# Four mask bytes at a time through the transposes of layer 0: a four-layer graph attention kernel on one core

## The chip, the core and the metric

The kernel runs on one core of a Trainium2 chip. The metric is the time of one execution on the device in microseconds, as the median over several runs; lower is better. A core has five engines that work side by side and meet only at semaphores: TensorE (PE in the profile; PEld is its loading of stationary operands), VectorE (DVE), ScalarE (ACT), GpSimd (POOL) and SyncE (SP, which here only starts transfers). 16 DMA engines move data.

## The reference: what is computed

There are 8192 nodes with 128 features each (`x`) and an 8192 x 8192 adjacency matrix `adj` of int32 zeros and ones. Four layers follow each other; each is an attention over the neighbours, a residual and a layer norm:

```python
e = leaky_relu(h1 + h2.T)
attention = softmax(where(adj > 0, e, NEG_BIG), axis=1)
x = layernorm(x + attention @ h)
```

Layer 0 works on `h = x` itself. Layers 1 to 3 multiply by a weight matrix first, layer 1 has no leaky ReLU, and layer 3 puts an ELU on the result. All four use the same `adj`.

## The kernel before

**Superblocks and parts.** The rows of `adj` are done in 16 superblocks `s` of 512 rows (4 tiles `t` of 128), its columns in 4 parts `m` of 2048. The kernel holds the mask turned over: on the partitions lie the neighbours `j` (the columns of `adj`), along a partition the rows `i`, since TensorE sums over partitions. A part has 16 blocks of 128 neighbours, which are worked off two at a time in 8 steps `c`, with `b` = 0 and 1 for the two blocks of a step.

**Where the mask comes from.** Only layer 0 reads `adj` (256 MB). `load_piece` on SP (L255) brings one piece of 128 rows x 2048 columns, 1 MB of int32, per tile and part. VectorE (`compare_piece`, L807) makes bytes of tiles 0 to 2, ScalarE (`sign_piece`, L432) those of tile 3. TensorE turns the bytes over (`turn_piece`, L629): two neighbouring bytes are read as one bfloat16 of 16 bits, so that a piece is 1024 columns wide and takes 8 transposes of 128 x 128 into one PSUM bank. ScalarE (`keep_piece`, L446) copies the bank as 1024 16-bit words to the part's place in `mask`. When all four tiles of a part are kept, SP saves the part to DRAM (`mask_scratch`, L283); layers 1 to 3 read it from there (L296) and turn nothing.

Two bytes that travel in one word end in one partition. So a pair of neighbouring columns of `adj`, that is, of nodes, lies in one partition, and everything that is indexed by node is dealt out in pairs as well:

```python
x_v = x.rearrange("(c p b) d -> p c (b d)", p=P, b=2)
adj_v = adj.rearrange("(s h p b) (m j) -> s h b m p j", h=2, p=P, b=2, m=PARTS)
pairs = mask[:, :, :].rearrange("p m (t c i b) -> p m t c i b", t=TILES, c=CHUNKS, b=2)
bytes16 = bytes_in[:, :, :].bitcast(BF16)
```

**What uses the mask.** In every layer VectorE makes the weights of a step from the mask (`step`, L926): one SCALAR_TENSOR_TENSOR of 128 x 512 per block in layers 0, 2 and 3 (L940: the larger of a row and a column factor, times the mask byte), one conversion in layer 1 (L937). The bytes of one block stand two bytes apart. In layer 0 TensorE multiplies each 128 x 128 tile of these weights with the node values `y` (L721), 8 matmuls per step. Each is a float32 matmul of 129 columns, which the trace shows as two records, so a step is 16 records. Up to 8 steps of VectorE's weights may lie ready (`RING`).

**Order of the work around the change.** It is written out by hand. On TensorE, `superblock0` (L703) puts one `turn_piece` of the next part behind each of the steps `c` = 0 to 3, so 16 turns in a superblock, 256 in the layer. `spread_w` (L671) follows the last step of part 2, two matmuls with zeros (L710) open each superblock. VectorE waits at the start of each part until all four tiles of it are kept, compares the pieces of the next part within the first three steps, and does the finishing of the superblock before (`tail`, L944, with the layer norm's sums) within part 1. The middle superblocks run in a hardware loop of two superblocks an iteration, 7 iterations.

**Around it.** At the start SP loads `x` into `X` (L267, four transfers of 1 MB), ACT loads the small inputs, POOL makes two identity matrices, one float32 and one bfloat16 (L309 to L315), and VectorE scores the nodes. At the end `normalise` writes each superblock's rows out (L558).

Of the kernel before, what the change touches and what calls it, by code (L numbers as in the profile page):

```python
# [6 lines left out]
P = 128  # L7
D = 128
TILES = 4
W = TILES * P  # L10
CHUNKS = 8
PB = 2 * CHUNKS
PCOLS = PB * P
RING = 8
LAYERS = 4
AHEAD = 1
SLOPE = [0.01, None, 0.2, 0.2]
# [6 lines left out]
ALU = mybir.AluOpType  # L24
ACT = mybir.ActivationFunctionType
AX = mybir.AxisListType
F32 = mybir.dt.float32
F32R = mybir.dt.float32r
BF16 = mybir.dt.bfloat16
# [15 lines left out]
def gat4(nc, x, adj, a0, w1, b1, a1, w2, b2, a2, w3, a3, out):  # L45
    N = x.shape[0]
    NB = N // P
    S = NB // TILES
    PARTS = NB // PB
# [4 lines left out]
    with ExitStack() as ctx:  # L54
        def sb(name, shape, dt, stack=ctx):
            return stack.enter_context(nc.sbuf_tensor(name, shape, dt))
# [4 lines left out]
        X = sb("X", [P, NB, D], F32)  # L61
        w_rows = sb("w_rows", [P, 2, W], F32)
        mask = sb("mask", [P, PARTS, TILES * PCOLS], U8)
        ident = sb("ident", [P, P], F32)
        ident16 = sb("ident16", [P, P], BF16)
        ones = sb("ones", [P, P], F32)
        zeros = sb("zeros", [P, W], BF16)
        Wl = {1: sb("W1", [P, D], F32), 2: sb("W2", [P, D], F32), 3: sb("W3", [P, D], F32)}
# [34 lines left out]
        Xnew = sb("Xnew", [P, TILES, D], F32)  # L103
# [3 lines left out]
        with ExitStack() as stack:  # L107
# [7 lines left out]
            adj_in = sb("adj_in", [P, TILES, PCOLS], I32, stack)  # L115
            bytes_in = sb("bytes_in", [P, TILES, PCOLS], U8, stack)
# [24 lines left out]
        ident_zeroed = sem("ident_zeroed")  # L141
# [61 lines left out]
        act_waited = sem("act_waited")  # L203
        sp_waited = sem("sp_waited")

        x_v = x.rearrange("(c p b) d -> p c (b d)", p=P, b=2)
        out_v = out.rearrange("(s h p b) d -> s p h (b d)", h=2, p=P, b=2)
        adj_v = adj.rearrange("(s h p b) (m j) -> s h b m p j", h=2, p=P, b=2, m=PARTS)
        words = mask[:, :, :].bitcast(I32)
        halves = mask[:, :, :].rearrange("p m (t w) -> p m t w", t=TILES).bitcast(U16)  # L210
        pairs = mask[:, :, :].rearrange("p m (t c i b) -> p m t c i b", t=TILES, c=CHUNKS, b=2)
        bytes16 = bytes_in[:, :, :].bitcast(BF16)

        def sums0(slot):

# [37 lines left out]
        @block.sync  # L253
        def _(sp):
            def load_piece(s, m, t):  # L255
                g = s * PARTS + m
                if not (isinstance(g, int) and g == 0):

                    if t == TILES - 1:
                        sp.wait_ge(piece_signed, g)  # L260
                    else:
                        sp.wait_ge(piece_compared, (g - 1) * (TILES - 1) + t + 1)
                sp.dma_start(adj_in[:, t, :], adj_v[s, t // 2, t % 2, m]).then_inc(adj_loaded[t], 16)

            xq = NB // 2 // 4
            for k in range(4):
                sp.dma_start(X[:, 2 * xq * k:2 * xq * (k + 1), :].rearrange("p (c b) d -> p c (b d)", b=2),  # L267
                             x_v[:, xq * k:xq * (k + 1), :]).then_inc(x_loaded[k], 16)
            for t in range(TILES):
                load_piece(0, 0, t)  # L270

            def superblock0(s, last):
                for m in range(PARTS):
                    for t in range(TILES):
                        if m + 1 < PARTS:
                            load_piece(s, m + 1, t)
                        elif not last:
                            load_piece(s + 1, 0, t)

                    sp.wait_ge(piece_kept, TILES * (s * PARTS + m + 1))  # L280

                    sp.sem_inc(sp_waited, 1)
                    sp.dma_start(scratch[s, m].bitcast(I32), words[:, m, :]).then_inc(mask_saved[m], 16)  # L283

            with sp.Fori(0, S - 1) as s:
                superblock0(s, False)
            superblock0(S - 1, True)

            def load_part(l, s, m):

                if l == 1 or (l == 2 and isinstance(s, int)):
                    sp.wait_ge(pair_made, ((l * S + s - 1) * PARTS + m + 1) * CHUNKS)
                else:
                    sp.wait_ge(split_made, split_count(l, s - 1, CHUNKS * (m + 1)))
                sp.sem_inc(sp_waited, 1)
                sp.dma_start(words[:, m, :], scratch[s, m].bitcast(I32)).then_inc(mask_loaded[m], 16)  # L296

            for l in range(1, LAYERS):
                for m in range(PARTS):

                    sp.wait_ge(mask_saved[m], 16 * S)
                    load_part(l, 0, m)
                with sp.Fori(1, S) as s:
                    for m in range(PARTS):
                        load_part(l, s, m)

        @block.gpsimd
        def _(pool):
            nc.gpsimd.memset(ident[:, :], 0.0).then_inc(ident_zeroed, 1)  # L309
            nc.gpsimd.memset(ident16[:, :], 0.0).then_inc(ident_zeroed, 1)  # L310
            nc.gpsimd.memset(power[:, :], -0.5).then_inc(ident_zeroed, 1)
            pool.wait_ge(ident_zeroed, 3)
            for i in (ident, ident16):
                nc.gpsimd.affine_select(out=i[:, :], in_=i[:, :], compare_op=ALU.not_equal, fill=1.0, base=0,
                                        pattern=[[-1, P]], channel_multiplier=1).then_inc(ident_made, 1)  # L315

            pool.sem_inc(low_made, RING)

# [94 lines left out]
        def _(act):  # L413
# [129 lines left out]
            def normalise(l, s):  # L543
                act.wait_ge(norm_ready, l * S + s + 1)

                if l < LAYERS - 1:
                    act.wait_ge(scored, (l + 1) * S + s)
                    act.wait_ge(x_added, (l + 1) * S + s)
                act.wait_ge(x_kept, 16 * (l * S + s + 1))
                for t in range(TILES):  # L550
                    last = nc.scalar.activation(Xnew[:, t, :], Z[:, t, :], ACT.Identity,  # L551
                                                bias=shift[:, t:t + 1], scale=rstd[:, t:t + 1])
                last.then_inc(x_new, 1)
                act.wait_ge(x_new, l * S + s + 1)
                if l < LAYERS - 1:
                    act.dma_start(X[:, bass.ds(TILES * s, TILES), :], Xnew[:, :, :]).then_inc(x_kept, 16)
                else:
                    act.dma_start(out_v[s], Xnew[:, :, :].rearrange("p (h b) d -> p h (b d)", b=2))\  # L558
                        .then_inc(x_kept, 16)

            def superblock0(s, first, last):
# [64 lines left out]
        def _(pe):  # L626

            pe.sem_inc(pair_free, RING)
            def turn_piece(s, m, t):  # L629
                g = s * PARTS + m  # L630
                if t == TILES - 1:
                    pe.wait_ge(piece_signed, g + 1)
                else:
                    pe.wait_ge(piece_compared, g * (TILES - 1) + t + 1)
                if not (isinstance(g, int) and g == 0):

                    pe.wait_ge(piece_kept, (g - 1) * TILES + t + 1)
                for c in range(CHUNKS):
                    last = pe.transpose(ps[:, 4 + t, :].bitcast(BF16)[:, c * P:(c + 1) * P],  # L639
                                        bytes16[:, t, c * P:(c + 1) * P], ident16[:, :])  # L640
                last.then_inc(piece_turned, 1)

            pe.wait_ge(ident_made, 2)

            def make_constants():

# [155 lines left out]
        def _(dve):  # L802
# [42 lines left out]
            def make_constants():  # L845
# [16 lines left out]
                dve.wait_ge(fills_made, 4)  # L862
                chain.then(nc.vector.tensor_copy(bdot[:, :], ps[:, 0, 0:2]))

                dve.wait_ge(ident_made, 2)
                for l in (1, 2, 3):
                    chain.then(nc.vector.tensor_tensor(Wnat[l][:, 0:D], Wl[l][:, :], Wnat[l][:, 0:D], ALU.subtract))
                    nc.vector.tensor_copy(Wnat[l][:, D:VC], ident[:, DL:D]).then_inc(wnat_made, 1)
# [51 lines left out]
            def step(l, s, slot, m, c, ring):  # L920

                if l < 2:
                    dve.wait_ge(pair_free, (l * S + s) * NC + CHUNKS * m + c + 1)
                for b in range(2):
                    if l < 2:
                        to, made = (pair, bits_r)[l][:, ring, b, :], pair_made  # L926
                    elif b == 0:
                        dve.wait_ge(full_free, split_count(l, s, CHUNKS * m) + c + 1)
                        to, made = full[:, ring, :], full_made
                    else:  # L930

                        dve.wait_ge(low_made, split_count(l, s, CHUNKS * m) + c + 1)
                        to, made = split[:, ring, :], split_made
                    bits = pairs[:, m, :, bass.ds(c, 1), :, b].rearrange("p t c i -> p t (c i)")
                    weights = to.rearrange("p (t i) -> p t i", t=TILES)
                    if l == 1:
                        done = nc.vector.tensor_copy(weights, bits)  # L937
                    else:
                        rows = w_rows[:, slot, :] if l == 0 else ps[:, 6 + slot, :]
                        done = nc.vector.scalar_tensor_tensor(  # L940
                            weights, rows.rearrange("p (t i) -> p t i", t=TILES),
                            ccol[:, bass.ds(PB * m + c * 2 + b, 1)], bits, ALU.max, ALU.mult)
                    if b or l > 1:
                        done.then_inc(made, 1)  # L944
# [125 lines left out]
```

## Time and profile before

| | us |
|---|---|
| median of 3 runs | 3475.91 (3475.02 to 3477.38) |
| the profiled execution, its own time | 3477.3 |
| its span in the profile | 3475.5 |
| granted TensorE clock over the span, share of full speed | 0.977 |
| PE busy | 3277.6 (94%) |
| PEld busy | 2480.4 (71%) |
| DVE busy | 3228.0 (93%) |
| ACT busy | 1397.4 (40%) |
| POOL busy | 1546.2 (44%) |

Busy time counts instructions that are in flight on an engine, so a pipelined engine can be busy all the time and still have room. The layers follow each other in time: preparation up to about 64 us, layer 0 from there to about 1195 us, layer 1 to about 1720 us, layers 2 and 3 of some 877 us each. The profile gives, for each stretch, the busy time of each engine, what each engine waited for, and the chain of work that ended last: at each step back from the end, what released it. PEclk, the clock granted to TensorE, is 1.00 at 2.4 GHz and 0.50 at 1.2 GHz.

### The profile page before, as it was taken

What the parts mean: (1) busy time and instruction counts of PE and PEld (TensorE: products, weight loads), DVE (VectorE), ACT (ScalarE), POOL (GpSimd) and SP (SyncE); (2) the same over time, 40 slices, a digit from 0 to 9 for tenths busy, and PEclk for the clock granted to TensorE, in tenths of its full rate; (3) what the DMA queues carried; (4) which work ended last, traced back from release to release, by engine and by line L of the source; (5) the groups of instructions that cost most, each with busy time, mean ns of one, the idle gap of its engine ahead of it and who ended that gap; (6) DMA issues with size and microseconds to landing.
All of it is one profiled execution on the core that took longest, in us unless ns stands there. A gap on an engine that the chain in (4) does not pass through costs nothing.

```text
span 3475.5 us, 59315 instructions
## 1 busy us (share of the span) xinstructions
PE 3277.6 (94%) x17981; PEld 2480.4 (71%) x17981; DVE 3228.0 (93%) x6665; ACT 1397.4 (40%) x2191; POOL 1546.2 (44%) x1284
## 2 busy tenths in 40 slices
PE   3999999999999799999799999999989999999998
PEld 3999999999999778888665555555545555555555
DVE  8898898988989799999899999999989999999998
ACT  2554454544545330000154444444435444444443
POOL 3000000000000030101297878778768777777776
PEclk8999999999999899999899999999999999999999
DMA  6887787877878433444222222222221222222220
GB/s 238 315 328 274 285 318 288 316 288 282 316 288 317 185 127 143 152 155 154 94 88 76 91 79 88 79 76 91 79 79 62 96 84 75 91 79 87 91 78 31
DMA packets 91641, 561.36 MB, mean 162 GB/s; under 512 B 10384, under 2 KB 19728, under 8 KB 25872
## 3 DMA queue, kind: packets, MB, share of 16 engines
q1 hardware_dynamic: 77888, 541.10, 41.6%
q10 hardware_dynamic: 13520, 17.44, 1.4%
q8 instruction: 111, 1.82, 0.2%
q14 instruction: 122, 1.00, 0.1%
HBM read 474.62 MB, written 71.30 MB: 157 GB/s over the span
## 4 chain that ended last, share of the span: by engine, by line
PE 52%; issue 17%; POOL 15%; DVE 13%; ACT 2%; DVEq 1%; POOLq 0%; ACTq 0%; DMA 0%
PE ps L721 17%; PE ps L759 13%; POOL split_lo L346 13%; PE ps L765 10%; DVE pair L940 4%; PE ps L775 3%; PE ps L773 3%; PE ps L772 3%; DVE split L940 3%; PE ps L639 2%; DVE bytes_in L813 1%; POOL xsums L331 1%; PE ps L741 1%; ACT split_hi L590 1%; POOL rstd L322 1%
## 5 line engine op out<-in xcount | busy, mean ns | idle before, releaser
L346 POOL TENSOR_TENSOR split_lo<-split,split_hi 128x512 fp32r<-128x512 f32 x1024 | 1289.6, 1287 | 335.1 <-ACT split_hi L590 332.7
L765 PE MATMUL ps<-full,y_full 128*128 128x512 f32 x2048 | 1047.6, 593 | 3.5 <-DVE full L940 3.5
L721 PE MATMUL ps<-y,pair 128*128 128x129 f32 x8192 | 996.3, 280 | 24.9 <-issue 16.1
L721 PEld LDWEIGHTS ps<-y,pair 128*128 128x128 f32 x8192 | 958.6, 195 | 36.1 <-issue 23.8
L590 ACT ACTIVATE split_hi<-split 128x512 fp32r<-128x512 f32 x1024 | 624.7, 628 | 827.0 <-DVE split L940 791.1
L772 PE MATMUL ps<-split_hi,y_split_r 128*128 128x512 f32 x1024 | 811.9, 793 | 0.0
L940 DVE SCALAR_TENSOR_TENSOR full<-ps,ccol,mask 128x512 f32<-128x512 f32 x1024 | 762.6, 745 | 22.2 <-PE ps L765 0.8
L940 DVE SCALAR_TENSOR_TENSOR split<-ps,ccol,mask 128x512 f32<-128x512 f32 x1024 | 760.6, 743 | 0.0
L940 DVE SCALAR_TENSOR_TENSOR pair<-w_rows,ccol,mask 128x512 f32<-128x512 f32 x1024 | 719.9, 760 | 3.5
L322 POOL TENSOR_TENSOR rstd<-spread,power 128x4 f32<-128x4 f32 x64 | 75.7, 1183 | 1370.3 <-DVE minus L1002 1370.3
L759 PE MATMUL ps<-bits_r,y_r 128*128 128x512 f32 x2048 | 472.0, 391 | 9.8 <-issue 5.9
L453 ACT ACTIVATE mask<-ps 128x1024 uint16<-128x1024 uint16 x256 | 261.9, 1024 | 501.3 <-PE ps L639 501.3
L765 PEld LDWEIGHTS ps<-full,y_full 128*128 128x128 f32 x2048 | 383.8, 189 | 100.5 <-issue 21.0
L759 PEld LDWEIGHTS ps<-bits_r,y_r 128*128 128x128 f32 x2048 | 384.1, 188 | 91.7 <-issue 6.2
L775 PE MATMUL ps<-split_lo,y_split_r 128*128 128x512 f32 x1024 | 419.7, 410 | 24.2 <-POOL split_lo L346 22.7
L773 PE MATMUL ps<-split_hi,y_split_r 128*128 128x512 f32 x1024 | 406.1, 397 | 0.0
L937 DVE CAST bits_r<-mask 128x512 fp32r<-128x512 uint8 x1024 | 386.1, 448 | 13.0 <-PE ps L759 5.4
L772 PEld LDWEIGHTS ps<-split_hi,y_split_r 128*128 128x128 f32 x1024 | 193.9, 189 | 251.7 <-issue 195.0
L773 PEld LDWEIGHTS ps<-split_hi,y_split_r 128*128 128x128 f32 x1024 | 194.7, 190 | 242.2 <-issue 242.0
L813 DVE TENSOR_SCALAR bytes_in<-adj_in 128x2048 uint8<-128x2048 int32 x192 | 234.6, 1223 | 112.5 <-ACT mask L453 107.3
L775 PEld LDWEIGHTS ps<-split_lo,y_split_r 128*128 128x128 f32 x1024 | 192.1, 188 | 123.2 <-POOL split_lo L346 84.9
L551 ACT ACTIVATE Xnew<-Z,shift,rstd 128x128 f32<-128x128 f32 x256 | 104.9, 480 | 218.1 <-POOL shift L324 218.1
(105 smaller groups left out, 1793.2 us busy)
## 6 DMA issues: line engine op xcount, KB each, us to landing
adj_in<-in_adj_dram SPq DMA_DIRECT2D x256, 1024.0 KB, 6.9
mask<-mask_scratch SPq DMA_DIRECT2D x192, 1024.0 KB, 4.8
mask_scratch<-mask SPq DMA_DIRECT2D x64, 1024.0 KB, 4.2
X<-Xnew ACTq DMA_DIRECT2D x48, 256.0 KB, 4.2
X<-in_x_dram SPq DMA_DIRECT2D x4, 1024.0 KB, 14.0
out_dram<-Xnew ACTq DMA_DIRECT2D x16, 256.0 KB, 2.2
arows<-in_L_gnn_a_dram ACTq DMA_DIRECT2D x1, 128.0 KB, 5.6
W<-in_L_gnn_W_fc_dram ACTq DMA_DIRECT2D x1, 64.0 KB, 7.4
```

The source lines that it names most:

```text
L346: nc.gpsimd.tensor_tensor(split_lo[:, c % RING, :], split[:, c % RING, :], split_hi[:, c % RING, :].bitcast(F32), ALU.subtract).then_inc(l ...
L453: nc.scalar.activation(halves[:, m, t, :], ps[:, 4 + t, :].bitcast(U16), ACT.Copy)\
L590: nc.scalar.activation(split_hi[:, c % RING, :], split[:, c % RING, :], ACT.Copy)\
L721: mm = pe.matmul(sums0(slot)[:, t, 0:VC], pair[:, c % RING, b, t * P:(t + 1) * P], y[:, PB * m + 2 * c + b, :], start=False, stop=end and ...
L759: mm = pe.matmul(to, y1_r[:, 2 * c + b, part, :], bits_r[:, c % RING, b, :], start=opens and b + part == 0, stop=ends and b + part == 2, s ...
L765: pe.matmul(to, y_full[:, c, :], full[:, c % RING, :], start=opens, stop=False, skip_group_check=True).then_inc(full_free, 1)
L772: pe.matmul(to, y_split_r[:, c, 0, :], high, start=False, stop=False, skip_group_check=True)
L773: pe.matmul(to, y_split_r[:, c, 1, :], high, start=False, stop=False, skip_group_check=True)
L775: pe.matmul(to, y_split_r[:, c, 0, :], low, start=False, stop=ends, skip_group_check=True).then_inc(split_free, 1)
L813: nc.vector.tensor_scalar(bytes_in[:, t, :], adj_in[:, t, :], 0.0, None, ALU.is_gt)\
L937: done = nc.vector.tensor_copy(weights, bits)
L940: done = nc.vector.scalar_tensor_tensor(weights, rows.rearrange("p (t i) -> p t i", t=TILES), ccol[:, bass.ds(PB * m + c * 2 + b, 1)], bit ...
```

## The change

Four neighbouring bytes are read as one float32 word. A piece is then 512 words wide and takes 4 transposes of 128 x 128 float32 into the same PSUM bank, in place of 8 of bfloat16; they use the float32 identity, and the bfloat16 identity is no longer made. ScalarE's copy of the bank stays as it was, 1024 16-bit words. Four neighbouring columns of `adj` now lie in one partition, so nodes are dealt to partitions by fours: tile `t` of a superblock holds every fourth row of its 512, the transfers of `x` and of the output move 2 KB runs in place of 1 KB runs, and the rows of a loaded piece of `adj` are four rows apart in DRAM in place of two (each still 8 KB at a stretch). The bytes of one block stand four bytes apart in `mask`. No instruction changes its place in any engine's order, and no wait is added or taken away, but for those on the second identity.

```diff
+QB = 4
+QUADS = PB // QB
...
-        ident16 = sb("ident16", [P, P], BF16)
...
-        x_v = x.rearrange("(c p b) d -> p c (b d)", p=P, b=2)
-        out_v = out.rearrange("(s h p b) d -> s p h (b d)", h=2, p=P, b=2)
-        adj_v = adj.rearrange("(s h p b) (m j) -> s h b m p j", h=2, p=P, b=2, m=PARTS)
+        x_v = x.rearrange("(c p b) d -> p c (b d)", p=P, b=QB)
+        out_v = out.rearrange("(s p b) d -> s p (b d)", p=P, b=QB)
+        adj_v = adj.rearrange("(s p b) (m j) -> s b m p j", p=P, b=QB, m=PARTS)
...
-        pairs = mask[:, :, :].rearrange("p m (t c i b) -> p m t c i b", t=TILES, c=CHUNKS, b=2)
-        bytes16 = bytes_in[:, :, :].bitcast(BF16)
+        quads = mask[:, :, :].rearrange("p m (t c i b) -> p m t c i b", t=TILES, c=QUADS, b=QB)
+        bytes32 = bytes_in[:, :, :].bitcast(F32)
...
-                for c in range(CHUNKS):
-                    last = pe.transpose(ps[:, 4 + t, :].bitcast(BF16)[:, c * P:(c + 1) * P],
-                                        bytes16[:, t, c * P:(c + 1) * P], ident16[:, :])
+                for c in range(QUADS):
+                    last = pe.transpose(ps[:, 4 + t, c * P:(c + 1) * P],
+                                        bytes32[:, t, c * P:(c + 1) * P], ident[:, :])
                 last.then_inc(piece_turned, 1)
...
-                    bits = pairs[:, m, :, bass.ds(c, 1), :, b].rearrange("p t c i -> p t (c i)")
+                    k = 2 * c + b
+                    bits = quads[:, m, :, bass.ds(k // QB, 1), :, k % QB].rearrange("p t c i -> p t (c i)")
```

## Rows read from the trace of the kernel before

**Rows 1.** Busy time by stretch: layer 0, layer 2, layer 3; PE, PEld, DVE, ACT, POOL, clock, DMA share, GB/s.
```profile
64.00:1195.00 1131.00, 1085.70 (x10272) 1069.35 (x10272) 1003.07 (x1786) 548.20 (x529) 62.19 (x45) 0.98 0.77 297
...
1720.00:2600.00 880.00, 851.97 (x2724) 496.89 (x2724) 857.95 (x1609) 382.92 (x722) 696.50 (x577) 0.99 0.23 81
2600.00:3475.00 875.00, 841.11 (x2730) 501.69 (x2730) 836.79 (x1449) 386.17 (x744) 671.13 (x562) 0.98 0.22 77
```
**Rows 2.** Waits in layer 0 (64 to 1195 us): us in total, times, longest.
```profile
ACT adj_in L437 <- DMA adj_in<-in_adj_dram: 30.6, 28, 3.1
...
PE ps L721 <- DVE pair L940: 8.7, 15, 0.6
```
**Rows 3.** Chain that ended last, 440 to 590 us: start us, us, what.
```profile
461.49 2.05 PE ps L721 x16
463.54 0.45 PE ps L639 x8
463.99 1.84 PE ps L721 x16
...
466.28 7.20 PE ps L721 x64
...
474.34 1.78 PE ps L721 x16
...
499.99 1.03 ACT mask L453
...
528.54 2.05 PE ps L721 x16
```
**Rows 4.** The same chain from 60 to 1200 us, its shares by line.
```profile
by line: PE ps L721 52.4%; issue 15.0%; DVE pair L940 12.7%; PE ps L639 6.7%; DVE bytes_in L813 3.6%; DVE G L968 1.4%; DVE Z L976 1.4%; ACT mask L453 1.3%; PE ps L671 1.1%; DVE stats L993 1.1%; PE ps L710 0.5%; DVE mv L999 0.4%; DVEq L968 0
```
**Rows 5.** Single lines on TensorE: duration ns min/median/max, first and last start us.
```profile
L639 PEld LDWEIGHTS ps<-ident,bytes_in x2048: 97/98/152, 39.2 to 1173.1; 128*128 128x128 bf16 x187
L639 PE MATMUL ps<-ident,bytes_in x2048: 219/219/314, 39.4 to 1173.1; 128*128 128x128 bf16 x187
...
L651 PEld LDWEIGHTS ps<-ident,W x3: 143/146/230, 42.1 to 47.9; 128*128 128x128 f32 x3
L651 PE MATMUL ps<-ident,W x3: 272/284/421, 42.1 to 48.1; 128*128 128x128 f32 x3
...
L657 PE MATMUL ps<-WT,avec x12: 275/421/553, 44.4 to 50.7; 128*128 128x128 f32 x12
```
**Rows 6.** Timeline of PE at 44.75 us, and the clock granted around it.
```profile
44.57 0.50 PE L657 MATMUL ps<-WT,avec 128*128 128x128 f32 x3
44.90 0.27 PE L651 MATMUL ps<-ident,W 128*128 128x128 f32 x1
...
44.50:45.00 0.50, 0.50 (x5) 0.43 (x5) 0.00 (x0) 0.50 (x2) 0.50 (x1) 1.00 0.98 410
```
**Rows 7.** DVE by line and shape: busy us, mean ns; last a single line's ns min/median/max.
```profile
L940 DVE SCALAR_TENSOR_TENSOR full<-ps,ccol,mask 128x512 f32<-128x512 f32 x1024 | 762.6, 745 | 22.2 <-PE ps L765 0.8
...
L987 DVE SCALAR_TENSOR_TENSOR Z<-G,Z 128x512 f32<-128x512 f32 x16 | 10.9, 682 | 0.4 <-ACT G L541 0.4
L984 DVE TENSOR_SCALAR Z<-Z 128x512 f32<-128x512 f32 x16 | 6.7, 420 | 0.0
...
L968 DVE SCALAR_TENSOR_TENSOR G<-mean,flag,X 128x128 f32<-128x128 f32 x84 | 23.8, 346 | 0.0
...
L835 DVE SCALAR_TENSOR_TENSOR G<-X,arows 128x128 f32<-128x128 f32 x64 | 18.1, 286 | 0.0
...
L937 DVE CAST bits_r<-mask x1024: 407/418/1968, 1211.7 to 1699.6; 128x512 fp32r<-128x512 uint8 x171
```
**Rows 8.** The chain's first transfer, and the landing times of the `adj` pieces.
```profile
0.74 7.62 DMA X<-in_x_dram
...
DMA to landing us min/median/max: 4.7/6.9/15.6
```

More of the change, by code:

```diff
@@ L262, in load_piece @@
                         sp.wait_ge(piece_compared, (g - 1) * (TILES - 1) + t + 1)
-                sp.dma_start(adj_in[:, t, :], adj_v[s, t // 2, t % 2, m]).then_inc(adj_loaded[t], 16)
-            xq = NB // 2 // 4
+                sp.dma_start(adj_in[:, t, :], adj_v[s, t, m]).then_inc(adj_loaded[t], 16)
+            xq = NB // QB // 4
             for k in range(4):
-                sp.dma_start(X[:, 2 * xq * k:2 * xq * (k + 1), :].rearrange("p (c b) d -> p c (b d)", b=2),
+                sp.dma_start(X[:, QB * xq * k:QB * xq * (k + 1), :].rearrange("p (c b) d -> p c (b d)", b=QB),
                              x_v[:, xq * k:xq * (k + 1), :]).then_inc(x_loaded[k], 16)
@@ L309, in _ @@
             nc.gpsimd.memset(ident[:, :], 0.0).then_inc(ident_zeroed, 1)
-            nc.gpsimd.memset(ident16[:, :], 0.0).then_inc(ident_zeroed, 1)
             nc.gpsimd.memset(power[:, :], -0.5).then_inc(ident_zeroed, 1)
[L312 to L315, printed above, removed]
+            pool.wait_ge(ident_zeroed, 2)
+            nc.gpsimd.affine_select(out=ident[:, :], in_=ident[:, :], compare_op=ALU.not_equal, fill=1.0, base=0,
+                                    pattern=[[-1, P]], channel_multiplier=1).then_inc(ident_made, 1)
             pool.sem_inc(low_made, RING)
@@ L557, in normalise @@
                 else:
-                    act.dma_start(out_v[s], Xnew[:, :, :].rearrange("p (h b) d -> p h (b d)", b=2))\
+                    act.dma_start(out_v[s], Xnew[:, :, :].rearrange("p b d -> p (b d)"))\
                         .then_inc(x_kept, 16)
@@ L637, in turn_piece @@
                     pe.wait_ge(piece_kept, (g - 1) * TILES + t + 1)
-                for c in range(CHUNKS):
-                    last = pe.transpose(ps[:, 4 + t, :].bitcast(BF16)[:, c * P:(c + 1) * P],
-                                        bytes16[:, t, c * P:(c + 1) * P], ident16[:, :])
+                for c in range(QUADS):
+                    last = pe.transpose(ps[:, 4 + t, c * P:(c + 1) * P],
+                                        bytes32[:, t, c * P:(c + 1) * P], ident[:, :])
                 last.then_inc(piece_turned, 1)
-            pe.wait_ge(ident_made, 2)
+            pe.wait_ge(ident_made, 1)
             def make_constants():
@@ L863, in make_constants @@
                 chain.then(nc.vector.tensor_copy(bdot[:, :], ps[:, 0, 0:2]))
-                dve.wait_ge(ident_made, 2)
+                dve.wait_ge(ident_made, 1)
                 for l in (1, 2, 3):
```

## The prediction

> **What bounds the kernel now.** I read the busy times by stretch first. Layer 0 is the only stretch that turns anything; in its 1131 us PE is busy 1085.70 us and DVE 1003.07 us [rows 1], so neither has room to lose, and the waits and the chain must say which of them ends last, and where. In the waits of layer 0 [rows 2] PE's wait for VectorE's weights is only 8.7 us in 15 pieces of at most 0.6 us. The reader should see there that PE runs almost without a gap, yet once in a superblock it is VectorE that PE waits for. The chain [rows 3] shows the pattern of one superblock. From 461.49 to 499.99 us every piece is PE's: steps of 16 records of L721 and turns of 8 records of L639. At 499.99 us it passes to ScalarE's copy of the last turned tile of part 1, for which VectorE waits; then VectorE carries it through part 1, where it has the finishing of the superblock before to do beside its steps, until PE takes over again at 528.54 us. So of 67 us some 38.5 are PE's and 28.5 VectorE's. What PE saves counts only in its 38.5 us; in the other stretch it makes PE's short wait longer.
>
> How many turns lie on the chain: L639 has 6.7% of the 1140 us [rows 4], 76.4 us; at 0.45 us a turn [rows 3] that is 170 of the layer's 256. ScalarE's copy has 1.3%, 14.8 us, 14 times 1.03 us: after 14 of the turns the chain goes to ScalarE, so about 155 turns are followed by a step of PE's own.
>
> **What a turn costs now.** 64 records of L721 that follow a turn take 7.20 us, 16 that follow a turn take 1.84 us [rows 3]. The difference, 48 records, is 5.36 us, so a record is 0.1117 us, and 16 of them should take 1.787 us. That is what 16 records take that do not follow a turn (1.78 us at 474.34 us, behind float32 matmuls of L671). So a step behind a turn pays 0.053 us extra, and a turn costs 0.45 + 0.053 = 0.503 us. My reading of the extra: a step's first float32 stationary load must hide under the last transposing matmul, and a bfloat16 one is too short to hide it.
>
> **What it will cost.** A float32 transpose is already in the trace: L651 turns the three weight matrices, with three records for three transposes, so it is one pass and not the two records of a float32 matmul [rows 5]. Its duration is 272 ns at the least, against 219 ns for a bfloat16 one and 275 ns for one record of a float32 matmul of the same size, L657. The clock granted around the second of them, at 44.90 us, was 1.00, that is 2.4 GHz [rows 6]. So it streams like one float32 record, 53 ns (about 128 cycles of 2.4 GHz) longer than a bfloat16 one. The spacing of float32 records is 0.1117 us for 129 columns, 0.111 for 128. Four of them are 0.444 us: half as many transposes, each twice as long. The gain is therefore not half of the turns; eight at 0.45 become four at 0.444. What goes is the extra behind the turn, since the last transpose is now as long as a float32 record. On the way into a turn nothing is added: at 44.57 us three records of L657 last 0.50 us, so the last starts about 44.80 us, and L651 starts at 44.90 us, the usual spacing of float32 records [rows 6].
>
> A turn so costs 0.444 us in place of 0.503, 0.059 us less. With 155 turns on the chain that is **9.1 us**. The bounds: nothing saved, if four cost 0.45 and the extra stays; 0.225 us more saved per turn, 35 us, if a float32 transpose streamed as fast as a bfloat16 one. I take 0.059 because L651's duration is that of a float32 record to within 3 ns. Behind the last turn before ScalarE's copy the end moves from 7 x 0.056 + 0.219 = 0.613 us to 3 x 0.111 + 0.272 = 0.605 us: 14 times 8 ns, 0.1 us.
>
> **The rest of the change.** *The mask bytes four apart.* VectorE's reads change in all four layers, 3072 times L940 and 1024 times L937. L937 reads bytes two apart and takes 418 ns; L984, of the same number of elements, reads float32 words, which stand four bytes apart, and takes 420 ns [rows 7]. L940 takes 745 ns; a two-tensor instruction of this size over float32 words, L987, takes 682 ns, and a scalar read per partition explains the rest (346 ns for L968 with it, 286 ns for L835 without: 60 ns). So neither form is the faster for reading closer than four bytes; I cost this at nothing. *The 2 KB runs of `x`.* The chain starts with the first MB of `x`, which lands 7.62 us after its issue [rows 8]; VectorE and POOL start with it. Pieces of `adj` of the same size, in runs of 8 KB, land in 4.7 us at the best and 6.9 in the median. So the gain lies between 0 and 2.9 us; I take 0.5, by the median. The output's last transfer is shorter by no more than tenths. *The rows of `adj` four apart in DRAM.* Bytes and runs stay. If pieces landed later, the cover is this: nothing on DVE waits for them, and ScalarE waits 30.6 us in 28 of 64 times, at most 3.1 us [rows 2]; the DMA engines are 77% busy [rows 1], so they would have to be slower by about a quarter before they bound the layer. Nothing. *The second identity* is made in the first 3 us on POOL, beside the load of `x`: nothing.
>
> The sum: 9.1 + 0.1 + 0.5 = 9.7 us less. Against the profiled execution, 3477.3 us (1.8 of it outside the span), that is 3467.6; it lies 1.4 us above the median of the runs, so I forecast 3466.2 us. 0.2% (7 us) is about what a measurement can tell from no change, so this stands just beyond it. Late next is VectorE in part 1, whose 28.5 us stay.
>
> **The rivals.** *The extra stays* (18%): if it belongs to the change between transposing and multiplying, not to the short last transpose, a turn costs 0.444 + 0.053 = 0.497, 0.9 us are saved in all, and with the start the time is about 3474.5. For it: the extra shows only behind turns. Against it: the missing time, 0.053 us, is just what a bfloat16 record is shorter than a float32 one (219 against 272 ns [rows 5]).
>
> *A float32 transpose streams at full rate* (6%): four cost 0.225 us, 155 turns save 44 us with the extra gone too, 35 with it kept; 3431 to 3441 us. The durations of L651 speak against it. The Trainium skill, page "TensorE: Matmul & The Clock Gate", section Terms, says that trn2's load and matmul instructions have a transpose mode that is four times faster for float32; read as one pass in place of four this rival follows. By this trace it gains only a factor of two in streaming, since the 53 ns over bfloat16 are there at the full clock.
>
> *Slower: VectorE pays for the wider step* (4%). Place: L940 in layers 2 and 3, where DVE is idle for only 22 and 38 us [rows 1]. From 128 to 512 elements a two-tensor instruction grows from 286 to 682 ns [rows 7], 1.03 ns an element. If each 16 bytes newly touched cost one element's time, 64 more per instruction are 66 ns, 2048 times 135 us, less 60 us of idle: about 75 us, and more in layer 0: 3550 us or above. It decides from some 30 ns an instruction. Against it: L937 and L984 alike. The skill's page "SBUF — State Buffer", section "Door 1: The DMA port swizzle", has the rule behind it: 16-byte lines, full speed with at least two accesses to a line, and a penalty for each access to a new one. Four bytes apart there are still four to a line, which by its first half costs nothing.
>
> *Slower: switching costs more than now* (8%). If leaving a float32 transpose stalled PE for a whole further record (0.111 us) and entering one for as much, a turn would cost 0.444 + 0.222 = 0.666: 155 x 0.163 is 25 us more, 3501 us. It decides from 0.059 us a turn. The way in [rows 6] speaks against half of it.
>
> **How the numbers follow.** My forecast has 64%; its own range is 3463 to 3470, and about four fifths of it lie beyond 7 us. Faster by over 0.2%: 0.51 + 0.06 = 0.57. Within 0.2%: 0.13 + 0.18 = 0.31, and slower 0.12. The range reaches up to the rival in which the extra stays and a little beyond, 3478, and down to 3462 for a start that saves its most; the two far rivals are left out.
>
> **What would show it.** Right: L639 with 1024 records of some 272 ns, each turn on the chain about 0.44 us long, steps behind a turn at 1.79 us in place of 1.84, layer 0 shorter by 9 us, L940 at 745 and L937 at 418 ns, layers 1 to 3 as long as before. Wrong: steps behind turns still at 1.84 us or longer, L639 closer than 0.1 us together, L940 above 750 ns, or waits of VectorE for `adj`.

## The result, and the profile after

The changed kernel takes 3436.63 us in the median (3433.45 to 3441.41, 4 runs) against 3476.24 for the kernel before in the same series: a ratio of 0.9885, 95% interval 0.9873 to 0.9898, or 39.6 us less. The forecast was 9.7 us less, with a range that ended at 3462. So the direction was right and the size was short by a factor of four.

The two profiled executions (3477.3 and 3441.41 us) lie 35.9 us apart, and nearly all of it lies in layer 0: its first matmul with weights starts at 66.9 us in both profiles, its last starts at 1194.6 us before and at 1159.2 us now, 35.4 us earlier; from there to the end it takes 2280.9 us before and 2280.4 now. The busy times by stretch of the changed kernel (columns as in [rows 1]; layer 0, layer 3):

```profile
64.00:1165.00 1101.00, 1060.95 (x9264) 1047.08 (x9264) 1007.15 (x1806) 549.10 (x529) 59.73 (x46) 0.99 0.80 305
...
2560.00:3440.00 880.00, 840.64 (x2730) 501.75 (x2730) 838.87 (x1463) 387.19 (x744) 673.27 (x564) 0.98 0.21 77
```

The single lines that answer to [rows 5] and [rows 7] (duration in ns, min/median/max), the turn's and two of VectorE's:

```profile
L638 PEld LDWEIGHTS ps<-ident,bytes_in x1024: 139/141/231, 39.3 to 1137.6; 128*128 128x128 f32 x171
L638 PE MATMUL ps<-ident,bytes_in x1024: 272/273/477, 39.5 to 1137.8; 128*128 128x128 f32 x171
...
L940 DVE SCALAR_TENSOR_TENSOR full<-ps,ccol,mask x1024: 734/744/753, 1692.7 to 3417.0; 128x512 f32<-128x512 f32 x171
...
L937 DVE CAST bits_r<-mask x1024: 407/416/1968, 1175.6 to 1663.9; 128x512 fp32r<-128x512 uint8 x171
```

The transposes are what the prediction took them for: 1024 records of 273 ns. VectorE's reads four bytes apart cost nothing (744 and 416 ns). And the chain of one superblock, which answers to [rows 3] (start us, us, what), has every piece where the sum put it:

```profile
448.86 2.05 PE ps L720 x16
450.92 0.44 PE ps L638 x4
451.35 1.79 PE ps L720 x16
...
453.58 7.15 PE ps L720 x64
...
486.78 1.03 ACT mask L452
...
515.33 2.05 PE ps L720 x16
```

A turn takes 0.44 us, the step behind it 1.79 in place of 1.84, the 64 records 7.15 in place of 7.20. From one handover by VectorE to the next it is now 515.33 - 448.86 = 66.47 us; before it was 528.54 - 461.49 = 67.05 us [rows 3]. That is 0.58 us a superblock, some 9 us in 16, as forecast. The other 26 us of the profiles' 35.4 (30 of the medians' 39.6) are not in the turns.

They are in a place that the rows above did not show: behind each jump back of TensorE's loop, every two superblocks. The timeline of PE there, of the kernel before (start us, us, and in brackets the idle time before it and what ended it; "issue" is a wait for nothing that the profile shows):

```profile
560.72 0.61 PE L710 MATMUL ps<-zeros 128*128 128x258 bf16 x2 [3.03 <-issue]
561.13 2.79 PE L721 MATMUL ps<-y,pair 128*128 128x129 f32 x12
566.51 0.60 PE L721 MATMUL ps<-y,pair 128*128 128x129 f32 x4 [2.60 <-issue]
566.96 0.61 PE L639 MATMUL ps<-ident,bytes_in 128*128 128x128 bf16 x8
567.40 3.57 PE L721 MATMUL ps<-y,pair 128*128 128x129 f32 x16
```

and of the changed kernel, at the same jump:

```profile
547.09 0.40 PE L709 MATMUL ps<-zeros 128*128 128x258 bf16 x2 [3.00 <-issue]
547.32 1.95 PE L720 MATMUL ps<-y,pair 128*128 128x129 f32 x16
549.10 0.60 PE L638 MATMUL ps<-ident,bytes_in 128*128 128x128 f32 x4
```

Before, PE stops twice: 3 us at the jump, and 2.6 us more after 12 records, in the middle of the first step. All six jumps back of that profile have the second stop, always after 12 records; in the changed kernel none has. Behind a stop the slow clock often follows: the 16 records at 567.40 us before take 3.57 us, those at 547.32 us in the changed kernel 1.95 (each with the end of the last one). The granted clock is the last but two of the columns of [rows 1]; it was 0.53 in the first stretch, mostly the level of 1.2 GHz, and 1.00, that is 2.4 GHz, in the second:

```profile
567.40:570.77 3.37, 3.37 (x20) 3.31 (x18) 0.00 (x0) 1.02 (x1) 0.00 (x0) 0.53 0.03 7
547.32:549.10 1.78, 1.78 (x18) 1.78 (x17) 1.64 (x6) 0.00 (x0) 0.00 (x0) 1.00 0.94 341
```

From jump to jump it is (987.59 - 270.09) / 5 = 143.5 us before, 9.4 more than two superblocks of 67.05; and (957.68 - 267.43) / 5 = 138.05 now, 5.1 more than two of 66.47. The waits over the layer (us in total, times, longest) say the same; before:

```profile
PE ps L710 <- issue: 19.4, 6, 3.6
...
PE ps L721 <- issue: 16.1, 6, 3.0
```

After, the second of these lines is gone and the first is still there:

```profile
PE ps L709 <- issue: 19.9, 6, 3.7
```

So two parts have to be told apart: what the turns give, and why the second stop went.

### The profile page after: what moved, and what is told of

It reads as the page before. It is cut to its first block, busy times and chain, and to the rows that moved or that the text cites. A ratio compares the mean times of both kernels' runs of the same rounds, so it can differ in the third digit from the quotient of the medians.

```text
span 3439.6 us, 57264 instructions
## 1 busy us (share of the span) xinstructions
PE 3253.3 (95%) x16957; PEld 2458.8 (71%) x16957; DVE 3227.4 (94%) x6665; ACT 1399.0 (41%) x2191; POOL 1539.4 (45%) x1282
## 4 chain that ended last, share of the span: by engine, by line
PE 48%; issue 18%; POOL 18%; DVE 12%; ACT 2%; DVEq 0%; POOLq 0%; ACTq 0%; DMA 0%
PE ps L720 17%; POOL split_lo L345 16%; PE ps L758 13%; PE ps L764 8%; DVE pair L940 4%; PE ps L774 3%; PE ps L772 2%; PE ps L771 2%; PE ps L638 2%; DVE split L940 1%; DVE bytes_in L812 1%; POOL xsums L330 1%; POOL rstd L321 1%; DVE bits_r L937 1%; DVE G L968 1%
## 5 line engine op out<-in xcount | busy, mean ns | idle before, releaser
L720 PE MATMUL ps<-y,pair 128*128 128x129 f32 x8192 | 973.4, 277 | 13.7 <-DVE pair L940 13.7
L720 PEld LDWEIGHTS ps<-y,pair 128*128 128x128 f32 x8192 | 948.8, 193 | 25.9 <-DVE pair L940 18.4
L940 DVE SCALAR_TENSOR_TENSOR full<-ps,ccol,mask 128x512 f32<-128x512 f32 x1024 | 761.8, 744 | 22.4 <-PE ps L764 0.9
L940 DVE SCALAR_TENSOR_TENSOR split<-ps,ccol,mask 128x512 f32<-128x512 f32 x1024 | 759.8, 742 | 0.0
L940 DVE SCALAR_TENSOR_TENSOR pair<-w_rows,ccol,mask 128x512 f32<-128x512 f32 x1024 | 719.5, 759 | 3.5
L937 DVE CAST bits_r<-mask 128x512 fp32r<-128x512 uint8 x1024 | 387.2, 448 | 13.4 <-PE ps L758 5.6
```

Of the source, the lines that this page charges most:

```text
L720: mm = pe.matmul(sums0(slot)[:, t, 0:VC], pair[:, c % RING, b, t * P:(t + 1) * P], y[:, PB * m + 2 * c + b, :], start=False, stop=end and ...
L940: done = nc.vector.scalar_tensor_tensor(weights, rows.rearrange("p (t i) -> p t i", t=TILES), ccol[:, bass.ds(PB * m + c * 2 + b, 1)], bit ...
```

## The experiments

Two theories stand for the second stop. **P (place):** instructions reach TensorE in blocks; behind a jump the block that holds the target has to be fetched, and when the loop's first instruction lies near the end of its block, PE runs out before the next one is there. The change takes 20 turns with 4 transposes fewer, 160 instructions, out of the program ahead of the loop, and so shifts the loop. **L (length):** the loop's body is shorter by 256 instructions, and that does it.

### 1. Only the place, or only the length

In the first two runs nothing is changed but the place: increments of a semaphore that no one reads, at the start of TensorE's program.

```diff
             pe.sem_inc(pair_free, RING)
+            for _ in range(96):
+                pe.sem_inc(pads, 1)
```

The kernel before with 96 of them:

> The kernel before with 96 semaphore increments that nothing waits for at the start of TensorE's program, where TensorE is idle anyway. They only move every later instruction by 96 places. Theory P (place): the second stop behind each jump back of layer 0's loop depends on where the loop's first instruction lies in the stream as it is fetched; 160 fewer instructions ahead of the loop is, in blocks of 256 (16 KB of 64 bytes each), the same as 96 more. Then the second stops vanish here without any change to the transposes, the first ones stay, and the time falls by about 25 us to 3451. Theory L (length): the stop depends on how many instructions the loop's body has. Then both stops stay and the time stays at 3476.

Measured: 3446.89 us (3445.69 to 3450.64), ratio 0.9917, interval 0.99 to 0.9933: 29 us less without a single change to the transposes. One stop behind each of the six jumps. At the same jump as above:

```profile
550.06 0.40 PE L713 MATMUL ps<-zeros 128*128 128x258 bf16 x2 [3.37 <-issue]
550.29 1.99 PE L724 MATMUL ps<-y,pair 128*128 128x129 f32 x16
```

The changed kernel with 160:

> The changed kernel with 160 such increments at the start of TensorE's program, which puts the loop's first instruction where it was before the change. Theory P: the second stop is back behind each jump, after about 12 records of L721 as before, and only the gain of the turns is left: 3466 (between 3464 and 3468). Theory L: one stop, 3437 as in the changed kernel.

Measured: 3472.57 us (3466.33 to 3476.95, 10 runs), ratio 0.9987, interval 0.9977 to 0.9996. The second stop is back behind all six jumps, again after 12 records:

```profile
414.62 0.40 PE L712 MATMUL ps<-zeros 128*128 128x258 bf16 x2 [3.20 <-issue]
414.85 1.77 PE L723 MATMUL ps<-y,pair 128*128 128x129 f32 x12
420.93 1.02 PE L723 MATMUL ps<-y,pair 128*128 128x129 f32 x4 [4.31 <-issue]
421.75 1.06 PE L641 MATMUL ps<-ident,bytes_in 128*128 128x128 f32 x4
```

P's stop is there, but the time is 6.6 us over P's 3466 and outside its 3464 to 3468; experiment 3 comes back to this.

The other two put old and new turns on either side of the loop's border, so that place and length come apart (in both kernels the mask's rows come out in an order that the weights do not expect, so they serve for their times alone):

```diff
+                if in_loop[0]:
+                    for c in range(CHUNKS):
+                        last = pe.transpose(ps[:, 4 + t, :].bitcast(BF16)[:, c * P:(c + 1) * P],
+                                            bytes16[:, t, c * P:(c + 1) * P], ident16[:, :])
+                else:
...
```

> The changed kernel, but inside the loop (superblocks 1 to 14) turn_piece makes the 8 bfloat16 transposes again; outside it makes 4 of float32. The mask's rows so come out in another order than the weights read them, and the result is not the reference's. The loop lies where it lies in the changed kernel and its body is as long as before. Theory P: one stop behind a jump; the turns cost what they cost before, so about 3476 - 25 = 3451. Theory L: two stops, 3475.

Measured: 3446.65 us (3444.12 to 3448.67), ratio 0.9915, interval 0.9898 to 0.9931; one stop behind each of the six jumps.

> The counterpart: 4 float32 transposes inside the loop, 8 of bfloat16 outside it, where again the mask's rows come out in another order and the result is not the reference's. The loop lies where it lay before the change and its body is as short as after it. Theory P: two stops behind a jump, about 3467. Theory L: one stop, about 3438.

Measured: 3472.79 us (3468.21 to 3475.7, 10 runs), ratio 0.9986, interval 0.9977 to 0.9996; two stops behind each, and again some 6 us over P's number.

In all four the stops go with the place and not with the length: L is out. The long body at the new place has one stop, the short body at the old place has two.

### 2. The border moves with the place

> The kernel before with 16 idle increments at the start of TensorE's program. Theory P: the border of the fetched block comes 16 instructions earlier behind the jump, that is 8 records of L721 (each is a load and a matmul), so the second stop follows about 4 records in place of 12; the time is that of the kernel before, 3476, within a few us. Theory L: 12 records as before.

Measured: 3480.23 us (one run). The second stop comes after 4 records, at all six jumps, for instance:

```profile
559.80 0.39 PE L713 MATMUL ps<-zeros 128*128 128x258 bf16 x2 [2.79 <-issue]
560.03 0.61 PE L724 MATMUL ps<-y,pair 128*128 128x129 f32 x4
565.71 2.74 PE L724 MATMUL ps<-y,pair 128*128 128x129 f32 x12 [5.08 <-issue]
```

16 instructions moved the stop by 8 records, each a load and a matmul: the border is at a fixed place in the program. PE gets to it sooner and waits longer, 5.08 us in place of 2.60: what takes its time is the next block, not the work.

> The changed kernel with 256 idle increments there, 96 more than in the run that brought the second stop back. Theory P with blocks of 256 instructions: the loop lies in its block as in the changed kernel, so one stop behind each jump and 3437. If more instructions ahead of the loop as such did the harm, or blocks had another size: two stops, or one at another place, about 3472.

Measured: 3438.53 us (3434.75 to 3440.41), ratio 0.9892, interval 0.9876 to 0.9909: as the changed kernel, with one stop. So it is not instructions ahead of the loop as such that hurt; 160 bring the stop back and 256 do not.

What the blocks are: the profile's instruction queue, before, in the changed kernel, and in the kernel before with 96 increments, in that order (packets, MB, share of the DMA engines):

```profile
q8 instruction: 111, 1.82, 0.2%
```

```profile
q8 instruction: 97, 1.59, 0.2%
```

```profile
q8 instruction: 105, 1.72, 0.2%
```

1.82 MB in 111 packets are 16.4 KB a packet, and the 96 increments saved 6 packets, one for each jump back. The Trainium skill, page "Runtime: NRT & Kernel Launch", section Terms, says that each engine has an instruction memory that is refilled in blocks of 16 KiB; the packets agree. That a block holds 256 instructions was assumed when the pads were chosen; the packets bear it out. The two kernels of experiment 3, without TensorE's loop, have 94 packets before and 86 changed: 8 fewer for 256 turns with 4 transposes less, which are 2048 loads and matmuls. And the 256 increments of the last run made one packet more than the changed kernel has, 98 against 97.

The packets also show the fetch itself. In the kernel before, one of them starts in each of the two stops at the jump above (557.69 to 560.72 us and 563.91 to 566.51):

```profile
q8 instruction: 1, 0.02, 2.0%
```

```profile
q8 instruction: 1, 0.02, 2.4%
```

They start at 558.25 and 564.26 us, and PE goes on 2.5 and 2.3 us later. So it is at all 72 stops in the eight profiles that have the loop: in each of them one packet starts, and PE goes on 2.2 to 3.0 us after its start. In the changed kernel the two packets at the same jump start at 544.54 and 550.76 us, about as far apart; but PE, which went on at 547.09, does not stop: by P the border lies 160 instructions further on, 80 records, which at 0.112 us each are an estimated 9 us of work, and the second block is there after some 6 (550.76 + 2.3 - 547.09).

### 3. What the turns are worth without a jump

With the loop written out TensorE never jumps back, and the turns can be weighed alone. The same edit was made to both kernels:

```diff
-            with pe.Fori(1, S - 2, 2) as s:
-
-                superblock0(s, 1, False, False)
-                superblock0(s + 1, 0, False, False)
+            for s in range(1, S - 1):
+                superblock0(s, s % 2, False, False)
```

> The changed kernel with TensorE's loop of layer 0 written out: superblocks 1 to 14 one behind the other, no jump back on TensorE (the other engines keep their loops). A jump with one stop costs about 5 us over two undisturbed superblocks, six times, so 3437 - 30 = 3407 if the stops are TensorE's own. If they come from the other engines' jumps, 3437.

> The kernel before with TensorE's loop of layer 0 written out in the same way. A jump with two stops costs about 9.4 us, so 3476 - 56 = 3420. The distance to the changed kernel written out is what the turns alone are worth where no stop disturbs: by the prediction's own term 9 to 10 us. If the turns were worth only the 3.5 us that the run with both stops shows, the two lie 3 to 4 us apart.

Measured: the changed kernel written out takes 3409.74 us (3409.45 to 3409.87), ratio 0.981, interval 0.9794 to 0.9826; the kernel before written out 3420.72 us (3418.86 to 3421.19), ratio 0.9841, interval 0.9824 to 0.9857. The stops were TensorE's own: no wait of "issue" on PE over 0.3 us is left inside layer 0 of either, and the clock granted there is 1.00; the changed kernel's row:

```profile
64.00:1130.00 1066.00, 1050.51 (x9264) 1037.23 (x9264) 1004.25 (x1791) 549.35 (x529) 58.03 (x45) 1.00 0.81 315
```

The expectations were 3407 and 3420. The distance between the two, 11.0 us, is what the change is worth where no stop disturbs. In the two profiles 8.7 us of it lie between the first and the last matmul with weights (1061.2 and 1069.9 us); some 2 us lie ahead of and behind them, and where they come from was not looked into. The prediction's terms for the turns were 9.1 and 0.1. With one stop the distance is 3446.89 - 3436.63 = 10.3 us. With two stops it is only 3476.06 - 3472.57 = 3.5 us (that series' kernel before had 3476.06), and 3.3 us in the run with float32 turns in the loop alone.

The traces show where the rest goes. From jump to jump it is 143.5 us before, and 143.6 and 143.3 in those two runs: the 1.16 us that the turns of two superblocks save are lost again at the jump. From the start of the first stop to the start of the second turn behind it, it takes 13.48 us in the mean of the six jumps before, 14.53 in the changed kernel with 160 increments, and 14.08 with float32 turns in the loop alone. Part of it is the slow clock behind the second stop. Before, the four records and the turn that follow that stop take some 0.60 us and 0.61 to 0.70 behind five of the six jumps (the granted clock was 1.00 from 566.51 to 567.40 us); in the other two runs they take 1.02 and 1.06 us behind all six (0.50 from 563.71 to 565.37 us in the second):

```profile
563.71 1.02 PE L730 MATMUL ps<-y,pair 128*128 128x129 f32 x4 [3.79 <-issue]
564.52 1.06 PE L648 MATMUL ps<-ident,bytes_in 128*128 128x128 f32 x4
```

From the end of the second stop to the second turn it is so 4.41 us in the mean before, and 5.03 and 5.11 in the other two, some 4 us in six jumps. The two stops themselves, with the 14 matmuls between them, take 9.07 us in the mean before, 9.50 in the changed kernel with 160 increments, but 8.98 with float32 turns in the loop alone: their length is not what the two have in common. Why the clock fell earlier in the one kernel and later in the others was not tried.

The changed kernel written out beats both kernels: 27 us under the changed one, 66 under the one before.

## Why the prediction was wrong, point by point

- **What bounds the kernel**: the pattern of PE's 38.5 us and VectorE's 28.5 us was right for the superblocks within an iteration. "PE runs almost without a gap" was not, and this is the step that failed: behind each jump back PE lost 9.4 us. The rows had a sign of it: in [rows 1] PE is idle for 1131 - 1085.70 = 45.3 us, and the wait that the prediction quotes [rows 2] explains 8.7 of them. The two waits of "issue" shown above are another 35.5 us (19.4 and 16.1), and the prediction quoted from the waits only those on other engines. The chain's share of "issue" in [rows 4], 15.0%, would not have told: written out, without a stop, the kernels still have 13.0% before and 12.5% changed in the same window.
- **What a turn costs, and will cost**: right. The duration of L651, 272 ns, was that of the new transposes, 273; four took 0.44 us, and the step behind a turn lost its extra 0.05 us. The term was 9.2 us; 16 times 0.58 us are 9.3, layer 0 of the written-out pair gave 8.7, and the medians differ by 11.0 there and by 10.3 with one stop. That a load is hidden better behind a float32 transpose, as the prediction reads the 0.05 us, was not tested.
- **The rest of the change**: the mask bytes four apart and the rows of `adj` four apart in DRAM cost nothing, as taken (pieces land in 6.8 us in the median, 6.9 before). The start gave nothing in place of 0.5 us: the first MB of `x` lands 7.67 us after its issue, 7.62 before. The term that was missing, and so stood at nothing without a reason, is the place of the loop: "no instruction changes its place in any engine's order" is true, and yet every instruction behind the first turns moves forward in the program's memory. 160 fewer instructions ahead of the loop were worth 29 us by themselves (the kernel before with 96 increments, the same place by blocks of 256); 29 and the 10 of the turns are the 39.6 measured.
- **The rivals**: the measured 3436.63 lies where the rival with full-rate transposes put it (3431 to 3441; its 44 us should be 155 x (0.503 - 0.225) = 43), given 6%, but its mechanism is refuted: four transposes take 0.44 us, not 0.225. The number agreed by chance. The prediction took this rival from a factor of four for float32 in transpose mode, which the Trainium skill, page "TensorE: Matmul & The Clock Gate", section Terms, gives. The trace does not agree with it as the rival read it: a float32 transpose is one record at the spacing of a float32 matmul's record, of which the matmul has two. That is a factor of two against the matmul, and none over bfloat16 transposes of the same bytes (four in 0.44 us, eight in 0.45). The two slower rivals and the one in which the extra stays are refuted by L940 and by the steps of 1.79 us.
- **The signs to look for** were all there but one: layer 0 was to be 9 us shorter and was shorter by 35. With a turn, a step, L940 and L937 all at their forecast values, this told that the sum was right as far as it went, and not complete.

## What to carry to other kernels

The loop of layer 0, on an engine that bounds the kernel, had a price at each jump back, and that price depended on where the loop's first instruction fell among the blocks in which instructions are fetched: an edit that adds or drops instructions ahead of such a loop can move the time by more than the work that it removes. So look in the timeline at the first pieces behind a jump, for a stop of "issue" in the middle of a step; weigh an edit with the loop written out, or with idle instructions that restore the place, before crediting its gain to the work.

Not every loop pays. TensorE's loops in layers 1 to 3 jump back 13 times each, and the profile before has no wait of "issue" on PE and no packet of the instruction queue from 1280 to 1680, 1820 to 2540 and 2720 to 3440 us, where they run. A pass of theirs is some 270 to 340 loads and matmuls; one of layer 0's is some 2570 (two superblocks, from the counts in [rows 1]). At which length between the price begins was not tried.

And a transpose of 32-bit words is not half the work of two of 16-bit words on TensorE: four took 0.44 us and eight of the others 0.45, and only the 0.05 us behind the turn were won.

## What the runs showed of the hardware that was not expected

- 96 increments that nobody reads, in a program of 3476 us, made it 29 us faster.
- At every one of 72 stops behind a jump, a packet of 16 KiB on the instruction queue started 2.2 to 3.0 us before PE went on.
- A float32 transpose of 128 x 128 has one record and streams at the pace of one float32 matmul record: 0.44 us for four, against 0.45 us for eight of bfloat16; a float32 matmul that follows bfloat16 transposes started 0.05 us late, behind float32 transposes it did not.
- The next block behind a jump came about 9 us after PE ran out at the jump, whether PE had 4 or 12 records to do in between (559.80 - 2.79 = 557.01 and 565.71 - 557.01 = 8.7 us with 4, 566.51 - 557.69 = 8.8 us with 12).
